# A graph network with three node tables: x2 is no longer stored, pruning moves into the norms pass, and one product of the heads pass moves to GpSimd

**Profile.** One profiled execution on the slowest core, in us unless ns is written; L12 is line 12 of the kernel. 1 busy time (PEld: TensorE's weight loads), 2 busy tenths in 40 slices (PEclk: granted clock), 3 DMA queues, 4 the chain that ended last, 5 costly groups with the idle time before them and its releaser, 6 DMA issues. The chain is left out here.

```text
span 4739.0 us, 87438 instructions
## 1 busy us (share of the span) xinstructions
PE 4064.3 (86%) x18429; PEld 2761.6 (58%) x18429; DVE 3747.8 (79%) x12241; ACT 2964.9 (63%) x7184; POOL 2621.1 (55%) x3468
## 2 busy tenths in 40 slices
PE   5888888598888777777468887999998999999998
PEld 4667777476656555555234444666665555555554
DVE  5888999697666557777688875777776999999998
ACT  3989999797777567787434443000006777777776
POOL 5766777476444344443265552766654555555554
PEclk9999999898999889999589998999999999999999
DMA  5999777576999646666477774888874555555554
GB/s 134 241 243 248 268 270 266 188 209 194 284 285 280 205 120 194 183 185 183 127 208 218 215 211 129 241 239 239 238 223 146 162 162 161 162 160 162 162 160 123
DMA packets 767526, 951.08 MB, mean 201 GB/s; under 512 B 142535, under 2 KB 558358, under 8 KB 767228
## 3 DMA queue, kind: packets, MB, share of 16 engines
q1 hardware_dynamic: 641020, 710.70, 49.3%
q0 software_dynamic: 126208, 237.32, 19.1%
HBM read 632.97 MB, written 438.68 MB: 226 GB/s over the span
## 5 line engine op out<-in xcount | busy, mean ns | idle before, releaser
L2365 PE MATMUL o_pRZ<-whhT,o_x3T 128*128 128x512 f32 x1564 | 737.3, 594 | 0.0
L2330 ACT ACTIVATE o_xg<-gi_bias 128x1536 f32<-128x1536 f32 x196 | 287.6, 1468 | 627.8 <-PEq L188 627.8
L665 ACT ACTIVATE d_x<-d_v,d_nm,d_rs 128x256 f32<-128x256 f32 x1173 | 619.5, 708 | 26.1 <-DVE d_nm L533 26.1
L2282 POOL DMA_INDIRECT o_xg<-E,node_i x391 | 491.4, 1257 | 149.5 <-issue 110.9
L2370 PE MATMUL o_pN<-whhT,o_x3T 128*128 128x256 f32 x1564 | 402.7, 380 | 0.0
L743 PE MATMUL d_pH<-W1x,d_x1T 128*128 128x256 f32 x1564 | 399.5, 385 | 0.0
L2365 PEld LDWEIGHTS o_pRZ<-whhT,o_x3T 128*128 128x128 f32 x1564 | 282.6, 191 | 197.5 <-issue 187.5
L2140 PE MATMUL gi_pRZ<-wihT,gi_aT 128*128 128x512 f32 x792 | 374.2, 595 | 0.0
L2370 PEld LDWEIGHTS o_pN<-whhT,o_x3T 128*128 128x128 f32 x1564 | 267.1, 191 | 150.0 <-issue 129.9
L1014 POOL DMA_INDIRECT sum_Xd<-in_x,dst_i x198 | 187.4, 946 | 234.0 <-DVE efeat L1110 138.5
L743 PEld LDWEIGHTS d_pH<-W1x,d_x1T 128*128 128x128 f32 x1564 | 272.4, 194 | 46.0 <-issue 1.4
(11 more groups left out here) (389 smaller groups left out, 11781.7 us busy)
## 6 DMA issues: line engine op xcount, KB each, us to landing
X<-d_x SPq DMA_DIRECT2D x585, 256.0 KB, 2.4
E<-gi_gi SPq DMA_DIRECT2D x198, 384.0 KB, 3.6
d_x<-in_x SPq DMA_DIRECT2D x195, 256.0 KB
o_xg<-X SPq DMA_DIRECT2D x195, 256.0 KB, 4.8
out<-o_out SPq DMA_DIRECT2D x195, 256.0 KB, 3.0
MSG<-n_msg SPq DMA_DIRECT2D x198, 128.0 KB, 2.7
sum_m<-MSG SPq DMA_DIRECT2D x198, 128.0 KB
X<-sum_x SPq DMA_DIRECT2D x198, 128.0 KB
```

The costliest lines, as they stand in the source:

```text
L665: last = nc.scalar.activation(place(into, i)[0:R, j, :], place(frm, i)[0:R, j, :], ACT.Identity, bias=nm[s][0:R, k, n, j:j + 1], scale=rs[ ...
L2282: nc.gpsimd.indirect_dma_start(out=xg[i.slot][0:R, j, :], out_offset=None, in_=rows4[:, :], in_offset=bass.IndirectOffsetOnAxis(ap=g["node ...
L2330: nc.scalar.activation(xg[i.slot][0:R, 0:G, D:4 * D], g["gi_bias"][0:R, :].unsqueeze(1).to_broadcast([R, G, 3 * D]), ACT.Copy)\
L2365: nc.tensor.matmul(pRZ[2 * s + j][0:R, :], lhs(i, j, k), g["whhT"][:, k, 0:2 * D], start=(k == 0), stop=(k == KC - 1))
```

**Old kernel.**

| | before |
|---|---|
| time, median of 3 runs | 4693.48 us (4687.99 to 4711.31) |
| profiled execution, its own time | 4741.08 us |
| span of the profile | 4739.0 us |
| granted TensorE clock, mean | 0.953 |
| TensorE busy | 4064.3 us (86%) |
| VectorE busy | 3747.8 us (79%) |
| ScalarE busy | 2964.9 us (63%) |
| GpSimd busy | 2621.1 us (55%) |
| read and written in memory | 632.97 MB, 438.68 MB |

**Task.**

```python
def L0(x, src, dst, w, lock, W, b):            # pruned message passing
    norm_in = norm(x, axis=0)
    norm_all = norm(norm_in) / 256
    W_eff = where(abs(W) < 0.1 * norm_all / norm_in, 0, W)
    msg = w[:, None] * (x @ W_eff.T)[src]
    n = norm(msg, axis=1)
    msg = where((n < 0.1 * mean(n)) & ~lock, 0, msg)
    return segment_sum(msg, dst) + b
def L1(x, src, dst, W0, att_src0, att_dst0, b0):   # 8 heads of 32, self loops added
    h = (x @ W0.T).reshape(n, 8, 32)
    alpha = segment_softmax(leaky_relu(a_s[src] + a_d[dst], 0.2), dst)
    return elu(segment_sum(alpha * h[src], dst) + b0)
def L2(x, e, W, A, src, dst):                  # one head, with edge features
    z = x @ W.T
    alpha = segment_softmax(leaky_relu(z[src] @ a1 + z[dst] @ a2 + e @ a3, 0.2), dst)
    return segment_sum(alpha * z[src], dst)
def L3(x, rel, w_ih, w_hh, b_ih, b_hh, src, dst, etype):
    red = segment_sum(x[src] + rel[etype], dst)
    return gru_cell(red, x)
x1 = layernorm(x + L0(...)); x2 = layernorm(x1 + L1(...))
x3 = layernorm(x2 + L2(...)); out = layernorm(x3 + L3(...))
```

**Change tried.** The table X2 is gone. `dense` stores x3 alone, in rows of 260 numbers (`ROW = D + 4`) whose last four hold the ratio of x2 to x3 of that row, made by two more small GpSimd operations for four pairs and one more small ScalarE copy for each pair. Attention gathers rows of X3, scales its logits and weights by the ratio, and writes to a third part of X3; its lag goes from 35 to 36 blocks, and it has three banks for `pH` and one for `pC` in place of two and two. `prune` is no longer a phase of its own: its steps run at the head of each engine's list in `edge_norms`. In `edge_heads` the product `Ho`, half of it by VectorE and half in four ScalarE operations before, is one GpSimd operation; `pT` gets a second bank and `pA` two in place of three, and the product with `Ho` moves to the end of TensorE's turn. In `prepare` the loads are in another order, with four semaphores in place of one.

```diff
+ROW = D + 4
...
-        for phase in (prepare, dense, prune, edge_norms, edge_sum, edge_heads, edge_attention, edge_inputs, node_gru):
+        for phase in (prepare, dense, edge_norms, edge_sum, edge_heads, edge_attention, edge_inputs, node_gru):
...
-            dve.wait_ge(loaded, 16 * NLOAD)
+            dve.wait_ge(rows_loaded, 16 * 4)
...
+class Prune:
...
+    def tensor(self, pe, pn):
+        pe.wait_ge(self.summed, 1)
+        self.nc.tensor.matmul(pn, self.ones[:, :], self.nk2[:, 0:1], start=True, stop=True).then_inc(self.pe_done, 1)
+
+    def scalar(self, act, pn):
+        nc = self.nc
+        nc.scalar.activation(self.nk[:, :], self.g["colsq"][:, :], ACT.Sqrt).then_inc(self.act_done, 1)
+        act.wait_ge(self.pe_done, 1)
+        nc.scalar.activation(self.na[:, :], pn, ACT.Sqrt).then_inc(self.act_done, 1)
...
+    def vector(self, dve):
+        nc, g, NB = self.nc, self.g, self.g["NB"]
+        na, thr, flag, absw, W0r = self.na, self.thr, self.flag, self.absw, self.W0r
+        count = [0]
+
+        def done(ins):
+
+            count[0] += 1
+            ins.then_inc(self.step, 1)
+            dve.wait_ge(self.step, count[0])
+
+        done(nc.vector.memset(self.ones[:, :], 1.0))
+        nc.vector.tensor_tensor(self.nk2[:, 0:1], g["colsq"][:, 0:1], g["colsq"][:, 1:2], ALU.add).then_inc(self.summed, 1)
+        nc.vector.tensor_scalar(self.second[:, :], g["src2_i"][:, :], 0.0, float(NB * P), ALU.is_gt, ALU.mult)
+        done(nc.vector.tensor_tensor(g["ends2_i"][:, :], g["ends_i"][:, :], g["ends2_i"][:, :], ALU.add))
+        done(nc.vector.tensor_tensor(g["src2_i"][:, :], g["src_i"][:, :], g["src2_i"][:, :], ALU.add))
+        nc.vector.tensor_tensor(g["src3_i"][:, :], g["src2_i"][:, :], self.second[:, :], ALU.add)
+        dve.wait_ge(self.w0_loaded, 16)
+        dve.wait_ge(self.act_done, 2)
+        done(nc.vector.reciprocal(thr[:, :], self.nk[:, :]))
+        done(nc.vector.tensor_scalar(na[:, :], na[:, :], 1.0 / D, None, ALU.mult))
+        done(nc.vector.tensor_scalar(flag[:, :], na[:, :], 1e-8, None, ALU.is_gt))
+        done(nc.vector.tensor_scalar(na[:, :], na[:, :], THR_W, None, ALU.mult))
+        done(nc.vector.tensor_scalar(thr[:, :], thr[:, :], na[:, :], None, ALU.mult))
+        done(nc.vector.scalar_tensor_tensor(absw[:, :, :], W0r[:, :, :], -1.0, W0r[:, :, :], ALU.mult, ALU.max))
+        for k in range(KC):
+            done(nc.vector.tensor_scalar(absw[:, k, :], absw[:, k, :], thr[:, k:k + 1], flag[:, :], ALU.is_lt, ALU.mult))
+        done(nc.vector.tensor_tensor(absw[:, :, :], absw[:, :, :], W0r[:, :, :], ALU.mult))
+        nc.vector.tensor_tensor(g["Weff_T"][:, :, :], W0r[:, :, :], absw[:, :, :], ALU.subtract).then_inc(self.weights, 1)
...
+        RO = Steps(sm("dense_root_pool", c), "e0:0 e1:0 e2:0 a1:0 a2:0 a3:0 a4:0 a5:0 a6:0 b1:0 b2:0 b3:0 b4:0 c1:0 c2:0")
+        A = Steps(sm("dense_act", c), "ex:11 x1:8 x3:18 rh:18 x1T:9")
...
-        places = {"x": 4, "v0": 8, "v1": 8, "x1": 8, "x2": 4, "x3": 4, "x1T": 2, "ex": 2, "u": 2}
-        t = {n: [sb(f"d_{n}{s}", [P, 2, D], F32, c) for s in range(k)] for n, k in places.items()}
+        places = {"x": 4, "v0": 8, "v1": 8, "x1": 8, "x3": 4, "x1T": 2, "ex": 2, "u": 2}
+        t = {n: [sb(f"d_{n}{s}", [P, 2, ROW if n == "x3" else D], F32, c) for s in range(k)] for n, k in places.items()}
...
-                    sp.wait_ge(*A.at(i, "x3"))
-                    sp.dma_start(rows_of(g["X2"][0:N, :], i), part("x2", i)).then_inc(stored["x2"][i.slot], 16)
+                    sp.wait_ge(*A.at(i, "rh"))
                     sp.dma_start(rows_of(g["X3"][0:N, :], i), part("x3", i)).then_inc(stored["x3"][i.slot], 16)
...
+                    pool.wait_ge(*RO.at(j, "b4"))
+                    one = lambda a, l: a[:, l, :, :].rearrange("p b g -> p (b g)")
+                    ratio = rho[s][:, :, :].rearrange("p b g -> p (b g)")
+                    nc.gpsimd.tensor_tensor(one(w, 0), one(ve[s], 2), one(rs[s], 2), ALU.mult).then_inc(RO.sem, 1)
+                    pool.wait_ge(*RO.at(j, "c1"))
+                    nc.gpsimd.tensor_tensor(ratio, one(w, 0), one(rs[s], 1), ALU.mult).then_inc(RO.sem, 1)
...
-                        act.wait_ge(stored["x2"][old.slot], old.dma())
                         act.wait_ge(stored["x3"][old.slot], old.dma())
-                    normalise(i, "x2", "v1", 1)
                     normalise(i, "x3", "v1", 2)
+                    R, G = size(i)
+                    s, n = where(i, 1)
+                    nc.scalar.activation(place("x3", i)[0:R, 0:G, D:ROW],
+                                         rho[s][0:R, n, 0:G].unsqueeze(2).to_broadcast([R, G, ROW - D]), ACT.Copy)\
+                        .then_inc(A.sem, 1)
...
+                PR.tensor(pe, pn[:, :])
...
+                        if i.fixed and not i.number:
+                            pe.wait_ge(PR.weights, 1)
...
+                PR.scalar(act, pn[:, :])
...
+                PR.vector(dve)
...
-        V = Steps(sm("heads_vec", c), f"hw:{LAG} st:{LAG + 2} eq:{LAG - 1} ag:{LAG + 2} ho:{LAG - 2} u:{LAG + 1} "
+        V = Steps(sm("heads_vec", c), f"hw:{LAG} st:{LAG + 2} eq:{LAG - 1} ag:{LAG + 2} u:{LAG + 1} "
                                       f"v:{LAG + 1}")
-        A = Steps(sm("heads_act", c), f"cy:{LAG} ex:{LAG + 1} T:4 hx:6 ho:{LAG - 2} x2:{LAG + 6}")
+        A = Steps(sm("heads_act", c), f"cy:{LAG} ex:{LAG + 1} T:4 hx:6 x2:{LAG + 6}")
         M = Steps(sm("heads_mat", c), f"ag:{LAG} t:3 hs:5")
         O = Steps(sm("heads_pool", c), "e:0 r:0")
         S = Steps(sm("heads_shift", c), "nm:0")
+        H = Steps(sm("heads_own", c), f"ho:{LAG - 2}")
         pair_of = lambda i: Item(4, NB // 2, 0, i.number // 2)
...
-        pT = ps("heads_pT", [P, 2 * KC, P], c)
+        pT = [ps(f"heads_pT{s}", [P, 2 * KC, P], c) for s in range(2)]
         pH = [ps(f"heads_pH{s}", [P, 2 * D], c) for s in range(2)]
-        pA = [ps(f"heads_pA{s}", [P, 2 * D], c) for s in range(3)]
-        bank = lambda i: pA[i.number % 3][:, 0:D]
+        pA = [ps(f"heads_pA{s}", [P, 2 * D], c) for s in range(2)]
+        bank = lambda i: pA[i.number % 2][:, 0:D]
...
-                        sp.dma_start(g["X2"][N + i.number * P:N + (i.number + 1) * P, :], x2[i.slot][:, :])\
+                        sp.dma_start(g["X3"][N + i.number * P:N + (i.number + 1) * P, :], x2[i.slot][:, :])\
...
+                    if i := now.back(LAG - 2):
+                        s = i.slot
+                        pool.wait_ge(*SM.A.at(SM.group(i.number // G), "xw"))
+                        pool.wait_ge(h_in[s], i.dma())
+                        if old := i.back(4):
+                            pool.wait_ge(*M.at(old, "ag"))
+                        nc.gpsimd.tensor_tensor(head(Ho[s % 4][:, :]), head(H1[s][:, :]), per_head(weights(i, 1, 0, HEADS)),
+                                                ALU.mult).then_inc(H.sem, 1)
...
-                    if i := now.back(LAG - 2):
-                        s = i.slot
-                        dve.wait_ge(*SM.A.at(SM.group(i.number // G), "xw"))
-                        dve.wait_ge(h_in[s], i.dma())
-                        if old := i.back(4):
-                            dve.wait_ge(*M.at(old, "ag"))
-                        nc.vector.tensor_tensor(head(Ho[s % 4][:, :])[:, 0:VH, :], head(H1[s][:, :])[:, 0:VH, :],
-                                                per_head(weights(i, 1, 0, VH)), ALU.mult).then_inc(V.sem, 1)
...
-                    if i := now.back(LAG - 1):
-                        s = i.slot
-                        if old := i.back(3):
-
-                            pe.wait_ge(*V.at(old, "u"))
-                        if i.number < 2:
-                            pe.wait_ge(ends_a, CE)
-                        pe.wait_ge(*V.at(i, "ho"))
-                        pe.wait_ge(*A.at(i, "ho"))
-                        nc.tensor.matmul(bank(i), g["ones_next"][:, :], g["bias1"][:, :], start=True, stop=False)
-                        nc.tensor.matmul(bank(i), g["ident"][:, :], Ho[s % 4][:, :], start=False, stop=False)
                     if i := now.back(3):
                         pe.wait_ge(src_in[i.slot], i.dma())
-                        if old := i.back(1):
+                        if old := i.back(2):
                             pe.wait_ge(*A.at(old, "T"))
                         for j in range(KC):
-                            last = nc.tensor.transpose(pT[:, j, :], Xs[i.slot][:, j * P:(j + 1) * P], g["ident"][:, :])
...
+                    if i := now.back(LAG - 1):
+                        s = i.slot
+                        if old := i.back(2):
+
+                            pe.wait_ge(*V.at(old, "u"))
+                        if i.number < 2:
+                            pe.wait_ge(ends_a, CE)
+                        pe.wait_ge(*H.at(i, "ho"))
+                        nc.tensor.matmul(bank(i), g["ones_next"][:, :], g["bias1"][:, :], start=True, stop=False)
```

(94 more changed lines are left out.)

118 lines of the change are left out of this document (67 added, 51 removed).

**Outcome.** Faster: a run takes 1.6% less time than it did.

| | before | after |
|---|---|---|
| time, median | 4702.40 us (4687.99 to 4713.17, 4 runs) | 4626.07 us (4622.96 to 4632.81, 4 runs) |
| ratio | | 0.9842, 95% interval 0.9807 to 0.9876 |
| span of the profile | 4739.0 us | 4631.0 us |
| read and written in memory | 632.97, 438.68 MB | 633.79, 389.09 MB |
| VectorE, ScalarE, GpSimd busy | 79%, 63%, 55% | 81%, 58%, 61% |

What follows compares the result with a forecast made beforehand. Node pass bound by ScalarE, then VectorE at 0.92; heads pass by engines waiting on each other in turns, TensorE keeping 2.47 us a block. Sum as written: 4693 - 55 - 70 - 10 + 5 = 4558 us, range 4490 to 4635.

Steps and rivals of the forecast that it cites:

- Node pass without the table of x2, 55 us forecast: Node pass: dropping two of six normalisations and one of four transfers a pair gains 6 to 7% of some 860 us.
- ScalarE lost about a fifth of its work: Node pass: 390 normalisations dropped take 206 us off ScalarE; the new copy of the ratio gives back 39 us.
- VectorE's busy share of 0.92: Node pass: VectorE, at 0.92 of the time, then sets the pace, so the gain is not 167 us.
- Heads pass, 70 us forecast: Heads pass: 0.94 us off ScalarE and 0.26 off VectorE bring a block from 3.15 to 2.8 us, gaining 70 us.
- GpSimd's product itself did fit: Heads pass: GpSimd, busy 93 of 200 us, takes one 128x256 product of an estimated 0.8 to 1 us, which fits.
- Pruning and loads, 10 us forecast: Pruning inside the norms pass saves a block boundary, reordered loads a few microseconds: 10 us together, an estimate.
- Attention 5 us slower: Attention pass: a small extra ScalarE copy a block and rows of 1040 bytes lose 5 us.
- The last pass: Last pass of the kernel: stays as it is, with no gain or loss.

**Why the total was near and its parts were not.**

The forecast was 4558 us with 4490 to 4635 as the range, and the kernel took 4626 us: inside the range, near its slow end, with 76 us gained. The forecast's terms (55, 70 and 10 gained, 5 lost) add up to 130 us, so to 4563; the 4558 leaves the loss of 5 out. The main cause of the gain is one that the forecast did not hold: in the attention pass VectorE reads TensorE's product pH one turn later, from three banks in place of two. With that alone put back the kernel took 4686 us, so it is worth 60 us, or 51 if each kernel is held against the kernel before run beside it. VectorE's wait for that product fell from 70.0 to 7.6 us over the pass, and the pass from 533 to 465 us. What is left of the gain is made up of smaller terms, the largest of them 34 us by a second bank of pT in the heads pass, against 21 us lost there.

- **Node pass without the table of x2, 55 us forecast.** The step that failed. That ScalarE lost about a fifth of its work was right (200 to 156 us of 200). That VectorE's busy share of 0.92 would then set the pace was wrong: the pass went from 841 to 833 us, and with the table stored and both normalisations made again it took 844 us, the whole kernel 4631. GpSimd was the limit beside ScalarE, and in the kernel before it was as full (busy 153 us of 200, 35 idle ahead of its transfers, only 2 of them waiting for VectorE). The forecast gave no term to it, with its 153 us of 200, but the gaps of 0.3 us ahead of each of its 101 transfers (34 us) and those between the dependent steps of its chain of roots fill the rest. The change even lengthened that chain by two steps, each 0.20 us and a gap of 0.08; 49 times in the pass that is an estimated 27 us. In the late stretch (500 to 700 us) TensorE indeed did 1089 products in 200 us where it had done 1126, and 1085 with the table stored again. In the early one (100 to 300 us) it did 1073 where it had done 1014, but did 1073 with the table stored again too, so this gain is not the table's and its cause stays open. With the 198 scatters of GpSimd left out the pass took 772 us, with four steps less in the chain, run with its scatters, 769 us. VectorE's wait for that chain was only where it showed: moved to the end of the turn, it turned up on ScalarE and TensorE, and the pass took 848 us.
- **Heads pass, 70 us forecast.** Total here 16 us, made of two parts that the forecast did not separate. The steady part, which was to fall from 3.15 to 2.8 us a block, rose from 624 to 644 us, 3.25 us a block. The work taken off ScalarE was not on the path: ScalarE waited for VectorE's last step of the turn (`nm`), then normalised, then copied the carried row, for which VectorE waited at the head of its next turn. With `nm` put at the head of the turn this part took 563 us. GpSimd's product itself did fit and was shorter than forecast (0.8 to 1 us forecast, 0.66 measured), but VectorE's product Hw took 476 ns on the mean beside it and 422 without; with the product put back on VectorE and ScalarE, which gives them their work again, the kernel was 22 us faster (31 against the kernel before run beside it) and this part took 623 us. Unforeseen was the filling of 36 blocks ahead, which fell from 107 to 71 us by the second bank of pT; with one bank it took 105 us and the kernel 4649.
- **Pruning and loads, 10 us forecast.** The profile shows 13.5 us ahead of the first product and 4.7 us at the pruning, 18 in all; no run isolates them, and the profile of before is of an execution 39 us above the median. The direction was right; the size was about half of what the profiles show.
- **Attention 5 us slower.** Wrong in sign, as above. What the extra copy and the rows of 1040 bytes cost was not tried alone; the pass is 68 us shorter with them. The comparison `eq` made a turn earlier is no part of the gain: with it put back alone the kernel took 4619 us and the pass 458. The change held the cause in view: three banks for pH are in its description, and VectorE's step that reads pH stands 4 turns behind the lag in place of 3. The forecast has no term for either.
- **The last pass** stayed as it was: 1134.3 and 1132.7 us from its first to its last transposes.

So 54 us too much in the heads (70 - 16) and 47 in the node pass (55 - 8) were partly made good by attention, 51 to 60 us gained where 5 were to be lost: the total fell inside the range by luck, through errors that cancel.

**What to carry to other kernels.**

Removing work from the busiest engine gains only down to the next limit, and an engine's busy time is not its load: add the issue gaps of its transfers and the gaps between dependent small steps before calling it slack. Where every engine runs a fixed list of turns, read the delays and bank counts of a diff as closely as its operations: here one turn and one bank were worth 51 to 60 us, while storing and computing a table of 50 MB again cost the node pass 11. Ask of each engine's freed time what it waits for at that place; in the heads pass ScalarE with 53 us less work in 200 simply waited longer for VectorE. And look for what the same kernel has still to give: one VectorE step moved from the end of its turn to the head took 81 us off the heads pass.

**What the runs showed of the hardware.**

An operation of GpSimd slows some of VectorE's beside it and leaves others alone. With both inputs in the on-chip buffer, SBUF, `Hw` went from 422 to 476 ns, `v` from 415 to 440 and the tiny `nm` from 152 to 383 ns on the mean; `eq` (one tensor and a scalar) from 274 to 312; `u`, one of whose inputs is the accumulator bank pA, did not lengthen (417 and 386). The medians of `Hw` and `nm` did not move (425, 153 to 154 ns): a few long ones, up to 1307 and 1046 ns, make the difference. The Trainium skill, "SBUF — State Buffer", section "SBUF: two separate sides", says that the port pair shared by VectorE and GpSimd is an exclusive lock and no splitting of bandwidth: a GpSimd operation, or one of VectorE in a two-port mode or (against a GpSimd operation that reads SBUF) with two SBUF inputs, holds it whole, and the other is blocked. The trace agrees in `Hw`, `v` and `nm`, which have two such inputs, in `u`, which has one, and in that single ones are long; `eq` has one such input, and whether it ran in a two-port mode is not shown by any run.

GpSimd's product of 128x256 fp32 took 0.66 us, VectorE's of the same size (`Hw`) 0.42 us. The Trainium skill, "GPSIMD Engine Reference", section "Engine selection", puts two-input operations on GpSimd at about twice VectorE's time; here it was 1.6 times (656 and 422 ns). GpSimd was not full in that pass: in 500 us of it GpSimd waited 109 us for ScalarE ahead of this product.

The gathers of rows of 1040 bytes in the attention pass took GpSimd a median of 1043 ns each, as those of 1024 bytes did before, and 200 us of that pass moved 251 GB/s after and 213 before. When the rows landed was not compared.
